# A Mamba block with a feed-forward branch: the convolution's taps read PSUM directly, shifted, instead of a padded copy in SBUF

## The diff under test

The tile `pre` is gone, and with it two of ScalarE's four operations for each X block. VectorE's taps read the PSUM bank itself: the tap that reaches back n tokens (n = 1, 2, 3) adds to `acc` from its token n on. What the three tokens of the preceding super-tile add to the first three outputs is summed on GpSimd once per super-tile, for all six blocks, at the end of its loop (`carry_over`); VectorE adds it to `acc` ahead of the first tap. The bank of an X block is taken by a later projection once all three taps are done (`tap_done`), where ScalarE's last read freed it before. The three taps of a block now stand in one slot, around the mask product, and FILL_SSD places the projections in other slots.

```diff
--- before.py
+++ after.py
@@ -38,9 +38,10 @@
 WROW = RPP * SEG
 
 
-FILL_SSD = {0: ("T", 0), 2: ("DT", 0), 3: ("X", 0), 4: ("GU", 0), 7: ("X", 1), 9: ("GU", 1), 11: ("DN", 0),
-            12: ("X", 2), 14: ("GU", 2), 16: ("DN", 1), 17: ("X", 3), 19: ("GU", 3), 20: ("DN", 2), 22: ("X", 4),
-            24: ("GU", 4), 26: ("DN", 3), 27: ("X", 5), 29: ("GU", 5), 31: ("DN", 4)}
+FILL_SSD = {0: ("T", 0), 2: ("DT", 0), 3: ("X", 0), 5: ("GU", 0), 8: ("X", 1), 10: ("GU", 1), 11: ("DN", 0),
+            13: ("X", 2), 14: ("DN", 1), 15: ("GU", 2), 18: ("X", 3), 19: ("DN", 2), 20: ("GU", 3), 22: ("X", 4),
+            24: ("GU", 4), 25: ("DN", 3), 27: ("X", 5), 29: ("GU", 5), 31: ("DN", 4)}
+
 
 FILL_ALONE = dict(enumerate([
     ("T", 0), ("DT", 0), ("X", 0), ("W", "gate"), ("W", "up"), ("X", 1), ("GU", 0), ("C", 0), ("GU", 1),
@@ -129,6 +130,11 @@
 def pj_freed(B, upto, by_act):
 
     return sum((k in BY_ACT) == by_act for k, _ in PJ[B][:upto + 1])
+
+
+def x_freed(s, j):
+
+    return CB * s + j + 1
 
 
 N_ACT, N_DVE = pj_freed(True, NPJ - 1, True), pj_freed(True, NPJ - 1, False)
@@ -259,7 +265,8 @@
         mv = sb("mv", [P, NQ, 2])
         rstd = sb("rstd", [P, NQ])
         xnt_h, xnt_l = sb("xnt_h", [P, KT, ST], F32R), sb("xnt_l", [P, KT, ST], F32R)
-        pre = sb("pre", [P, 2, BATCH, CONV_K - 1 + ST_B])
+        carry = sb("carry", [P, CB, BATCH, CONV_K - 1])
+        cstep = sb("cstep", [P, CB, BATCH, CONV_K - 1])
         halo = sb("halo", [P, CB, BATCH, CONV_K - 1])
         acc = sb("acc", [P, CB, ST])
         u = sb("u", [P, CB, ST])
@@ -356,7 +363,7 @@
         set_dve set_act pad_zero in_high in_low out_w w_trans w_high w_low
         spline_gate spline_up spline_down
         xn_ready var_ready rstd_ready xnt_high pj_done pj_act pj_dve
-        tap_done silu_tanh u_ready gate_tanh f_used o_used
+        tap_done carry_ready silu_tanh u_ready gate_tanh f_used o_used
         dt_exp dt_log ad_ready scan_done dt_ready decay_ready exp_acum parts_ready
         st_parts st_exp ld_rows ld_e pattern
         tt_psum tt_ready g_psum gm_ready b_psum b_ready et_psum et_ready
@@ -538,7 +545,10 @@
                 n = pj_index(B, kind, j)
                 if n >= PJ_BANKS[B]:
                     before = PJ[B][n - PJ_BANKS[B]]
-                    pe.wait_ge(sm["pj_act" if before[0] in BY_ACT else "pj_dve"], pj_count(s, B, *before))
+                    if before[0] == "X":
+                        pe.wait_ge(sm["tap_done"], x_freed(s, before[1]))
+                    else:
+                        pe.wait_ge(sm["pj_act" if before[0] in BY_ACT else "pj_dve"], pj_count(s, B, *before))
                 elif B:
 
                     pe.wait_ge(sm["pj_dve"], N_DVE * s)
@@ -676,6 +686,7 @@
 
                         pe.wait_ge(sm["pj_dve"], N_DVE)
                         pe.wait_ge(sm["pj_act"], N_ACT)
+                        pe.wait_ge(sm["tap_done"], CB)
                     for q in range(NQ):
                         last = nc.tensor.matmul(pseg[0][:, q * P:(q + 1) * P], u[:, XB, cols(q)],
                                                 u[:, XB + 1, cols(q)], start=True, stop=True)
@@ -835,19 +846,15 @@
                 elif kind == "X":
                     act.wait_ge(sm["pj_done"], pj_made(s, B, "X", j))
 
-                    if j >= 2 or B:
-                        act.wait_ge(sm["tap_done"], CB * s + j - 1)
                     if j == 0 and B:
 
                         act.wait_ge(sm["u_ready"], CB * s)
+                        act.wait_ge(sm["carry_ready"], s)
                     bank = pj[pj_bank(B, "X", j)]
                     batches = bank[:].rearrange("p (b t) -> p b t", b=BATCH)
 
-                    n = st.did(nc.scalar.activation(pre[:, j % 2, :, 0:CONV_K - 1], halo[:, j], ACT.Copy))
-                    nc.scalar.activation(pre[:, j % 2, :, CONV_K - 1:], batches, ACT.Copy)
-
-                    nc.scalar.activation(acc[:, j, :], bank[:], ACT.Identity, bias=cb[:, j:j + 1],
-                                         scale=cw[:, j, CONV_K - 1:CONV_K])
+                    n = st.did(nc.scalar.activation(acc[:, j, :], bank[:], ACT.Identity, bias=cb[:, j:j + 1],
+                                                    scale=cw[:, j, CONV_K - 1:CONV_K]))
                     st.wait(n)
                     nc.scalar.activation(halo[:, j], batches[:, :, ST_B - CONV_K + 1:],
                                          ACT.Copy).then_inc(sm["pj_act"], 1)
@@ -1068,12 +1075,21 @@
 
             def tap(s, B, j, k):
 
+                a = acc[:, j, :].rearrange("p (b t) -> p b t", b=BATCH)
+                x_in = pj[pj_bank(B, "X", j)][:].rearrange("p (b t) -> p b t", b=BATCH)
                 if k == CONV_K - 2:
                     dve.wait_ge(sm["pj_act"], pj_count(s, B, "X", j))
+                    if s:
+                        if j == 0:
+                            dve.wait_ge(sm["carry_ready"], s)
+                        first = a[:, :, 0:CONV_K - 1]
+                        tapped[j] = st.did(V.tensor_tensor(first, first, carry[:, j], ALU.add))
+                        st.wait(tapped[j])
                 else:
                     st.wait(tapped[j])
-                a = acc[:, j, :].rearrange("p (b t) -> p b t", b=BATCH)
-                ins = V.scalar_tensor_tensor(a, pre[:, j % 2, :, k:k + ST_B], cw[:, j, k:k + 1], a, ALU.mult, ALU.add)
+                late = CONV_K - 1 - k
+                a = a[:, :, late:]
+                ins = V.scalar_tensor_tensor(a, x_in[:, :, 0:ST_B - late], cw[:, j, k:k + 1], a, ALU.mult, ALU.add)
                 if k:
                     tapped[j] = st.did(ins)
                 else:
@@ -1152,6 +1168,8 @@
                     q, g = divmod(k, G)
                     if A and k == 0:
                         step(s, A, B, "T", 0)
+                    x_now = FILL[B].get(k - 1, NOTHING)
+                    x_now = x_now[1] if A and x_now[0] == "X" else None
                     if B and k < NQ * G:
                         if g == 4:
                             dve.wait_ge(sm["o_psum"], NQ * r + q + 1)
@@ -1163,6 +1181,8 @@
                             dve.wait_ge(sm["s_decayed"], NQ * r + q + 1)
                             V.tensor_tensor(state[q % 2][:], state[q % 2][:], pm[:],
                                             ALU.add).then_inc(sm["s_ready"], 1)
+                        if x_now is not None:
+                            tap(s, B, x_now, 2)
                         if k not in POOL_M:
                             dve.wait_ge(sm["l_ready"], 32 * r + k + 1)
                             times_cb(V, k).then_inc(sm["m_dve"], 1)
@@ -1178,12 +1198,14 @@
                                 last = V.tensor_tensor(res[:, 2 * t:2 * t + 2, :], res[:, 2 * t:2 * t + 2, :], pd[t],
                                                        ALU.add)
                             last.then_inc(sm["evac_done"], 1)
+                    if A and x_now is not None:
+                        if not (B and k < NQ * G):
+                            tap(s, B, x_now, 2)
+                        tap(s, B, x_now, 1)
                     if A and k > 1 and FILL[B].get(k - 1, NOTHING)[0] not in (None, "X"):
                         step(s, A, B, *FILL[B][k - 1])
-                    for k_tap in range(CONV_K - 1):
-                        item = FILL[B].get(k - 1 - (CONV_K - 2 - k_tap), NOTHING)
-                        if A and item[0] == "X":
-                            tap(s, B, item[1], k_tap)
+                    if A and x_now is not None:
+                        tap(s, B, x_now, 0)
                     if not B:
                         if k == NORM_PARTS_SLOT:
                             norm_parts()
@@ -1317,6 +1339,24 @@
                                  ALU.mult).then_inc(sm["ad_ready"], 1)
                 Gp.tensor_scalar(tt_f[0:HEADS, :], dz[0:HEADS, :], 0.5, None, ALU.mult).then_inc(sm["dt_ready"], 1)
 
+            def carry_over(s):
+
+                pool.wait_ge(sm["pj_act"], pj_count(s, s > 0, "X", CB - 1))
+                if s:
+                    pool.wait_ge(sm["tap_done"], CB * s + CB)
+                n = CONV_K - 1
+                for k in range(n):
+                    w = bass.AP(cw, k, [[CB * CONV_K, P], [CONV_K, CB], [0, BATCH], [0, n - k]])
+                    out = cstep if k else carry
+                    ins = Gp.tensor_tensor(out[:, :, :, 0:n - k], halo[:, :, :, k:n], w, ALU.mult)
+                    link(ins)
+                    if k:
+                        part = carry[:, :, :, 0:n - k]
+                        ins = Gp.tensor_tensor(part, part, cstep[:, :, :, 0:n - k], ALU.add)
+                        if k < n - 1:
+                            link(ins)
+                ins.then_inc(sm["carry_ready"], 1)
+
             def body(s, A, B, more=True):
                 r = s - 1
                 for k in range(NQ * G):
@@ -1336,6 +1376,8 @@
                         split(s)
                     if A and more and k == STAT_SLOT[True] + NQ:
```

(2 more changed lines are left out.)

## The computation

```python
# x: (2, 2048, 256) float32; INTER 512, STATE 128, HEADS 32, CONV_K 4
xn = layernorm(x)
# branch 1: state-space layer
gate, hBC, dt = split(xn @ in_proj_w.T, [512, 1280])
hBC = conv1d_causal(hBC, conv_w) + conv_b      # each channel by itself, 4 taps over time
hBC = silu(hBC)                                # 768 channels = 6 blocks of 128
xs, B, C = split(hBC, [512, 640])
dt = clip(softplus(dt + dt_bias), 0, 100); A = -exp(A_log)
y = ssd(xs * dt, A * dt, B, C) + D * xs        # masked decay products and a carried state
y = rmsnorm(y * silu(gate)) * norm_w
# branch 2: feed-forward with weights made from spline control points
ffn = (silu(xn @ gate_w.T) * (xn @ up_w.T)) @ down_w.T
out = x + y @ out_proj_w.T + ffn
```

## The kernel as it stood

| what | before |
|---|---|
| measured time, median of 3 | 945.83 us |
| the profiled execution: its time, its span | 940.94 us, 939.2 us |
| granted TensorE clock, mean | 0.973 |
| TensorE busy | 819.2 us (87%) |
| VectorE busy | 673.2 us (72%) |
| ScalarE busy | 561.8 us (60%) |
| GpSimd busy | 392.3 us (42%) |
| the chain that ended last | TensorE 63%, VectorE 22%, issue 5%, GpSimd 4%, ScalarE 3% |
| of the chain, the taps (line 1076) | 6% of the span |

### Profiler output for the unedited kernel

How to read it: one execution, slowest core, us unless ns; L and a number is a source line. 1 busy time by engine, 2 the same in 40 slices (tenths; PEclk the granted TensorE clock), 3 DMA queues, 4 the chain that set the end, 5 groups by cost and what they waited for, 6 DMA issues and landing times.

```text
span 939.2 us, 14331 instructions
## 1 busy us (share of the span) xinstructions
PE 819.2 (87%) x5257; PEld 563.4 (60%) x5257; DVE 673.2 (72%) x999; ACT 561.8 (60%) x1052; POOL 392.3 (42%) x329
## 2 busy tenths in 40 slices
PE   1989728999889998999889998899889998999776
PEld 1468615668556774668556775568556775668434
DVE  6267517977599757977599757977599757876665
ACT  1475127773767547773767547773767547763682
POOL 4050908621466028621466028621466028621352
PEclk9999959999999999999999999999999999999998
DMA  4340310030200311030200311030200300030100
GB/s 143 145 148 1 53 31 1 3 47 13 68 1 8 54 35 33 4 49 11 68 1 8 55 34 35 1 48 13 68 1 8 54 27 20 8 47 9 46 1 23
DMA packets 29590, 33.41 MB, mean 36 GB/s; under 512 B 7376, under 2 KB 24272, under 8 KB 29136
## 3 DMA queue, kind: packets, MB, share of 16 engines
q1 hardware_dynamic: 29520, 32.50, 14.8%
HBM read 23.81 MB, written 8.68 MB: 35 GB/s over the span
## 4 chain that ended last, share of the span: by engine, by line
PE 63%; DVE 22%; issue 5%; POOL 4%; ACT 3%; SPq 2%; DMA 1%; DVEq 0%; POOLq 0%; ACTq 0%
PE ps L552 26%; PE ps L560 15%; DVE acc L1076 6%; PE ps L598 6%; DVE lm L382 5%; PE ps L579 4%; PE ps L734 3%; PE ps L742 2%; PE ps L512 2%; DVE inter L1099 2%; ACT lm L897 1%; PE ps L606 1%; DVE xin L965 1%; DVE res L1178 1%; DVE inter L1104 1%
## 5 line engine op out<-in xcount | busy, mean ns | idle before, releaser
L897 ACT ACTIVATE lm<-ps 128x512 f32<-128x512 f32 x256 | 152.0, 594 | 153.4 <-PE ps L579 152.8
L382 DVE TENSOR_TENSOR lm<-lm,gm 128x512 f32<-128x512 f32 x200 | 160.3, 805 | 70.7 <-ACT lm L899 70.7
L899 ACT ACTIVATE lm<-lm 128x512 f32<-128x512 f32 x256 | 162.0, 633 | 8.0
L1076 DVE SCALAR_TENSOR_TENSOR acc<-pre,cw,acc 128x512 f32<-128x512 f32 x144 | 153.1, 1063 | 9.5 <-ACT halo L852 9.4
L598 PE MATMUL ps<-lm,xpad 128*32 128x128 f32 x2048 | 109.0, 287 | 38.0 <-DVE y L1064 27.5
L382 POOL TENSOR_TENSOR lm<-lm,gm 128x512 f32<-128x512 f32 x56 | 76.6, 1368 | 151.3 <-ACT lm L899 151.2
L560 PE MATMUL ps<-wdn,inter 128*128 128x256 f32 x512 | 128.3, 396 | 1.5 <-DVE inter L1104 1.5
L579 PE MATMUL ps<-segr,segl 128*128 128x512 bf16 x256 | 98.8, 391 | 27.3 <-DMA segr<-a_parts 19.8
L598 PEld LDWEIGHTS ps<-lm,xpad 128*32 128x32 f32 x2048 | 41.5, 108 | 126.0 <-issue 90.1
L811 ACT ACTIVATE th<-ps 128x512 f32<-128x512 f32 x96 | 57.0, 594 | 95.6 <-PE ps L552 94.6
L552 PE MATMUL ps<-xnt_h,wgu_h 128*128 128x512 f32 x256 | 111.5, 435 | 1.6 <-DVE wgu_l L1047 1.5
(11 more groups left out here) (170 smaller groups left out, 1459.3 us busy)
## 6 DMA issues: line engine op xcount, KB each, us to landing
e_sb<-e_rows SPq DMA_DIRECT2D x64, 128.0 KB, 5.3
xin<-in_hidden_states SPq DMA_DIRECT2D x16, 256.0 KB, 3.9
res<-in_hidden_states SPq DMA_DIRECT2D x16, 256.0 KB, 3.0
out<-res SPq DMA_DIRECT2D x16, 256.0 KB, 2.3
spline_w<-wv SPq DMA_DIRECT2D x3, 1032.0 KB, 5.0
segl<-a_parts SPq DMA_DIRECT2D x96, 8.0 KB
segr<-a_parts SPq DMA_DIRECT2D x96, 8.0 KB
raw_in<-in_in_proj_w SPq DMA_DIRECT2D x1, 1376.0 KB, 6.1
```

What stands on the lines that cost most here:

```text
L382: return eng.tensor_tensor(slot, slot, gm[:, k // G, :].unsqueeze(1).broadcast_to([P, 4, P]), ALU.mult)
L897: nc.scalar.activation(slot, pseg[k % 2][:], ACT.Relu).then_inc(sm["seg_read"], 1)
L899: nc.scalar.activation(slot, slot, ACT.Exp, scale=-1.0).then_inc(sm["l_ready"], 1)
L1076: ins = V.scalar_tensor_tensor(a, pre[:, j % 2, :, k:k + ST_B], cw[:, j, k:k + 1], a, ALU.mult, ALU.add)
```

## On the chip

New time over old: 1.080, so slower.

The changed kernel takes 1019.09 us (median of 4 runs, 1019.03 to 1023.12) against 945.12 us before: the ratio is 1.080, 95% interval 1.077 to 1.083. The forecast was 928 us.

The account below looks back on a forecast made before the run. TensorE was taken as busy 87% of the span, waiting on VectorE in one stretch per super-tile. Sum: 8 x (3.1 + 0.5 elsewhere - 1.3) = 18 us saved, so 928 us, range 910 to 952.

Parts of the forecast that it names:

- Taps of about 0.7 us: VectorE's taps, with the shifted input read from PSUM: from 1063 ns to about 0.7 us, 144 x 0.36 = 52 us less work.
- Five taps fall from 6.6 to 3.5 us, and the time follows: In the stretch per super-tile where the chain runs on VectorE (467 to 485 us in one): five taps save 3.1 us.
- the old chain: Chain of waits in the kernel before: on TensorE for 63%, but on VectorE in one stretch of each super-tile.
- Waits of 0.5 to 1.5 us at two or three of six blocks: TensorE's waits for a projection's bank, held two to three us longer: about 2.7 us of matmuls against roughly 4 us.
- a term of 1.3: The 1.3 us per super-tile that the forecast's sum subtracts, against the gains of 3.1 and 0.5 us.
- Partly hidden where VectorE sets the pace: The expected bank waits of some 0.5 to 1.5 us would partly not show where VectorE sets the pace anyway.
- Small sums under 0.3 us each: VectorE's sums with the carried tokens give back under 0.3 us each, one or two of them in the VectorE-paced stretch.
- The bad case: VectorE busy with its queue at every handover: TensorE loses 1.5 us at 48 blocks, 72 us; 962 us; slower 0.18.
- about 55 us of gain: The gain that the strongest way to the other side sets against its 72 us of TensorE losses, giving 962 us.
- 8 x 3.6 = 29 us: Gain side of the forecast's sum: 3.1 us in the stretch plus 0.5 elsewhere, for each of 8 super-tiles.

## Review

### Why the prediction was wrong

The forecast was 928 us with a range of 910 to 952; the time is 1019.09 us, 8.0% above before.

In what follows an X block is a projection that is convolved, six in each super-tile; a super-tile is one of the eight stretches of 512 tokens, and seven of them are projected in the loop of 32 slots; a tap is one of VectorE's three multiply-adds for a block; the table says in which slot each projection stands.

**The main cause.** The change keeps an X block's PSUM bank until VectorE has done its third tap. There are two banks in the loop, and the up projection that follows needs this very bank. The same kernel, with the taps reading a copy in SBUF and the bank freed when ScalarE had read it, took 969.96 us, 49 us less. With nothing but TensorE's wait for the third tap put into that kernel, so that no instruction differs, it took 1066.89 to 1092.32 us: when the taps read SBUF, the hold alone costs 97 us by the fastest of four runs. In the changed kernel TensorE waits 49.2 us for taps, in 35 waits.

**"Taps of about 0.7 us": right.** A tap was forecast to fall from 1063 ns to about 0.7 us when one input comes from PSUM; it measured 745 ns. The Trainium skill, "SBUF — State Buffer", section "Who interferes with whom", says that a VectorE instruction with two SBUF inputs contends with a GpSimd instruction that reads SBUF. The traces agree. With an input in PSUM all 144 taps took 733 to 751 ns, also the 69 that ran while GpSimd worked. With both in SBUF the 66 that ran while GpSimd was idle took 742 to 753 ns, and the 78 beside it 1332 ns on average, 2409 at the longest. With the bank held, taps from PSUM and no copy ahead of them are together worth 48 us (1019.09 against 1066.89).

**"Five taps fall from 6.6 to 3.5 us, and the time follows": failed.** VectorE has 26 us less to do and ScalarE 21 us, and the kernel is 74 us longer. The saving was counted along the old chain, in a stretch where VectorE set the pace and TensorE waited for the sum into `y`. That wait did shrink, from 27.5 to 10.4 us over the kernel, though the taps need not be the cause: in the kernel before with only the new table it is 14.6. But the change put the taps between an X block and the matmuls behind it, at every block, and there the new waits are larger than what was saved.

**"Waits of 0.5 to 1.5 us at two or three of six blocks": mis-sized.** There were 35 waits in the 7 super-tiles of the loop, at five blocks of six, 1.4 us each and 4.5 at the longest: 7.0 us in each super-tile, where the sum had a term of 1.3. The estimate counted ScalarE's pass, three taps and a mask product, about 4 us. It left out the rest of VectorE's queue: in the case shown in this profile the bank came free 5.5 us after the block's last matmul, with a product for `y`, itself 0.88 us late because it waits for TensorE, and the small add ahead of the taps.

**"Partly hidden where VectorE sets the pace": failed, and the other way round.** There the hold is longest: TensorE's wait for taps at that block is 0.6 to 4.5 us, 2.2 on average over the seven super-tiles, and nowhere else above 1.8. The chain of waits of the changed kernel, where GpSimd is busy too:

```profile
505.73 2.02 DVE lm L389
507.75 0.34 DVE stats L962
508.08 1.86 DVE acc L1086
...
510.63 0.68 DVE y L1071
511.31 0.67 DVE acc L1092
...
512.00 0.76 DVE acc L1092
...
512.80 2.92 PE ps L562 x6
```

The mask product and the small add, both with all inputs in SBUF, take 2.02 and 1.86 us in front of the taps, the sum into `y` stands between the first tap and the second, and TensorE waits 3.1 us.

**"Small sums under 0.3 us each": mis-sized.** The add of the carried sum took 455 ns on average and 1923 at the longest. Without it the kernel took 996.69 us, 22 us less.

**The table of slots and the taps in one slot were not priced: missing terms.** With the copy, the early release and the old table the kernel took 980.04 us, 35 us above before. There TensorE waits 41.1 us for the sum into `y`, which stands behind the taps, in place of 27.5. How much of the 35 us is the placing and how much the carried sum was not separated. With the hold and the taps from PSUM, still at the old table, it took 1050.56 us (one run), 70.5 us more, and the new table wins 31 us of that back: TensorE's waits for taps fall from 89.8 to 49.2 us, and those for the gate product rise from 10.9 to 35.8. In this order the 74 us are 35 + 70.5 - 31.5. The table's worth is no fixed term: in the kernel before, where the taps stand in three slots and no bank is held, the new table alone costs 30 us (974.24 us).

**TensorE's clock was not priced either.** Its matmuls are the same, and busy for 847.6 us in place of 819.2. Not all of this is owed to the hold: with the copy and the early release they are still busy for 840.6 us. In stretches of the kernel after (us; busy us of TensorE's matmuls and weight loads, VectorE, ScalarE and GpSimd; granted clock, DMA share, GB/s):

```profile
500.00:506.00 6.00, 3.44 (x28) 1.89 (x27) 3.89 (x6) 4.48 (x8) 5.70 (x4) 0.93 0.00 0
506.00:512.00 6.00, 3.70 (x24) 1.85 (x16) 5.93 (x6) 3.66 (x7) 3.91 (x4) 0.78 0.00 0
512.00:518.00 6.00, 5.20 (x19) 3.42 (x20) 2.01 (x4) 1.08 (x2) 0.00 (x0) 0.50 0.00 0
518.00:524.00 6.00, 6.00 (x47) 3.91 (x46) 3.63 (x10) 2.77 (x6) 2.41 (x3) 0.93 0.01 4
```

TensorE was busy 3.4 and 3.7 of 6 us, and its clock then stood at 0.50, the lower of its two levels (1.2 of 2.4 GHz): six matmuls that take 1.66 us elsewhere took 2.92. The Trainium skill, "TensorE: Matmul & The Clock Gate", section "HAM oscillation — how this bites in real kernels", describes a TensorE that is starved, there by waits for a DMA, loses its clock and then runs slowly when work comes. This trace agrees, with waits for VectorE.

**The bad case was seen, but as unlikely, and priced too low.** The strongest way to the other side was 1.5 us lost at each of 48 blocks, 72 us, against about 55 us of gain: 962 us, inside a chance of 0.18 for slower. The waits for taps stayed below that, 49.2 us at 35 blocks. The gain is what was wrong: 55 us is as much as all the work that VectorE was expected to save (52 us), while the forecast's own sum counted 8 x 3.6 = 29 us of it, and against 29 the same way gives 989 us. Of a gain the traces show 17.1 us less waiting for `y`; against it stand also 24.9 us more waiting for the gate product and 28.4 us more busy time at the lower clock, which had no term.

### What to carry to other kernels

Before a copy out of a scarce buffer is taken away, count when the last reader now ends, with all that stands ahead of it in that reader's queue, and who takes the buffer next; with two banks, a short copy that frees one early can be worth more than the busy time it costs. Price such a handover where the reader's engine is busiest, not at its mean. A schedule that is rearranged to make room for a longer hold has a worth that depends on the rest of the change: here the same table cost 30 us in the old kernel and won 31 in the new one, so measure it in both.

### What was not expected of the hardware

- An add of six elements a partition, both inputs in SBUF, took 149 to 1923 ns in the kernel after. 20 of the 42 took 149 to 166 ns; the other 22 took 515 ns or more, and each of these ended 0.02 or 0.03 us after the end of a GpSimd instruction. A small instruction is not a short one when it is held up behind GpSimd's.
- Two taps from SBUF in a row took 4.51 us beside GpSimd; of the 69 taps from PSUM that ran beside it none took over 749 ns.
- Two copies of 27.9 and 9.9 us in all were taken from ScalarE, and its busy time fell by 21.4 us only. Their records overlap with their neighbours' (the first of a pair starts at 402.58 and lasts 0.21 us, the second starts at 402.69), so summed durations overstate what an engine saves.
